# A Householder tridiagonalization that changes engines with the size of the block: sums and panel products from one product with x as weights, x split on GpSimd, panel ends shared

## What was changed

For one and two blocks (`DIRECT`), `x`, a unit column and the panel `WVn` lie side by side in one tile; one float32 product per block, with `x` broadcast as weights, gives the pivot, the norm and the products of the panel. A second product, after those with the matrix, gives the row of the panel; `store_w` moves from GpSimd to VectorE. For three to five blocks the three-way split of `x` moves from VectorE to GpSimd, and the norm and pivot move to VectorE. For up to three blocks (`EARLY`) `ax` and its dot product (the former code, now the helpers `finish_ax` and `dot_ax`) come before the reciprocal. For all sizes `y` is now finished on GpSimd, and its mask is folded into `rax` and `zero_below`. At a panel end GpSimd clears the panel and VectorE copies one of the two transposed halves. Indentation is shortened here.

```diff
-WVn = sb("WVn", [P, 2 * PW, NB])
+WVX = sb("WVX", [P, 2 * PW + 2, NB])
+units, x, WVn = WVX[:, 0, :], WVX[:, 1, :], WVX[:, 2:2 * PW + 2, :]
...
+EARLY = 3
+DIRECT = 2
...
+    def store_w(t, B, s, i):
+      dve.wait_ge(v_stored, 2 * t + 4)
+      dve.wait_ge(gu_ready, t + 1)
+      dve.wait_ge(a_ready, t + 1)
+      STT(out=wcol(B, s, i), in0=vcol(B, s, i), scalar=minus_2a[:, 0:1], in1=minus_gucol(B, s, i), op0=ALU.mult, op1=ALU.subtract).then_inc(w_done, 1)
...
+            def product_of(q):
+              by = c_ps[:, 2:w + 2] if q == 0 else row_ps[:, 0:w]
+              if q:
+                dve.wait_ge(c_ready, t + 1)
+              if n == 1:
+                return rows_sum(VW[:, kb, 0:w], by, corr[:, kb, q:q + 1], prod2[:, kb, q, 0:w])
+              return TT(prod2[:, B, q, 0:w], VW[:, B, 0:w], by.rearrange("p (o n) -> p o n", o=1).to_broadcast([P, n, w]), ALU.mult)
+
...
+
+            dve.wait_ge(x_new, t + 1)
+            if n <= DIRECT:
+              split_x()
+              if not first:
+                store_w(t - 1, B, *((s, i - 1) if i else (s - 1, SEG - 1)))
+            elif n <= C_FIRST:
+              TT(part[:, 0:1], x[:, kb:kb + 1], unit, ALU.mult).then_inc(pivot_ready, 1)
+              rows_sum(x[:, B], x[:, B], part[:, 1:2], junk2[:, B]).then_inc(norm_ready, 1)
               panel_products()
-              split_x()
...
+            has_pair = ch.done(STT(out=pair[:, 0:1], in0=rinv[:, :], scalar=ss_ps, in1=root[:, :], op0=ALU.mult, op1=ALU.add))
+            if n <= DIRECT:
+              dve.wait_ge(w_done, t + 1)
+              has_corr = ch.done(product_of(0))
+            elif n <= C_FIRST:
+              correct()
             if t:
               dve.wait_ge(pivot_sn_ready, t)
+            ch.reach(has_pair)
             TT(sn[:, :], half[:, :], pair[:, 0:1], ALU.mult).then_inc(sn_ready, 1)
-            if n <= C_FIRST:
-              correct()
+            if n == 2:
+              ch.reach(has_corr)
+              has_corr = ch.done(V.tensor_reduce(corr[:, B, 0], prod2[:, B, 0, 0:w], AX, ALU.add))
+            elif n > DIRECT and n <= C_FIRST:
+              sum_correction()
+            if n <= EARLY:
+              dve.wait_ge(av_ready, t + 1)
+              has_summed = ch.done(V.tensor_reduce(summed[:, B], av[:, B, 0:SPLIT], AX, ALU.add))
             dve.wait_ge(sn_ready, t + 1)
             STT(out=v[:, kb:kb + 1], in0=unit, scalar=sn[:, 0:1], in1=x[:, kb:kb + 1], op0=ALU.mult, op1=ALU.add).then_inc(v_ready, 1)
             has_pair = ch.done(STT(out=pair[:, 1:2], in0=sn[:, :], scalar=al_ps, in1=sn[:, :], op0=ALU.add, op1=ALU.mult))
-            if n <= C_FIRST:
-              sum_correction()
+            if n <= EARLY:
+              if n > DIRECT:
+                dve.wait_ge(corr_ready, t + 1)
+              ch.reach(has_summed)
+              finish_ax()
+            if n <= DIRECT:
+              has_row = product_of(1)
+              if n == 1:
+                has_row.then_inc(corr_ready, 1)
+              else:
+                has_row = ch.done(has_row)
             dve.wait_ge(zero_ready, t + 1)
             ch.reach(has_pair)
             TS(pair[:, :], pair[:, :], zero[:, 0:1], None, ALU.max).then_inc(g_ready, 1)
             if n > C_FIRST:
               correct()
+            if n <= EARLY:
+              dot_ax()
+            if n == 2:
+              ch.reach(has_row)
+              V.tensor_reduce(corr[:, B, 1], prod2[:, B, 1, 0:w], AX, ALU.add).then_inc(corr_ready, 1)
             dve.wait_ge(g_ready, t + 1)
             V.reciprocal(rec[:, :], pair[:, :]).then_inc(rec_ready, 1)
             if n > C_FIRST:
               sum_correction()
             dve.wait_ge(rec_ready, t + 1)
             has_r = ch.done(TS(r[:, :], rec[:, 0:1], half[:, 0:1], 4.0, ALU.mult, ALU.mult))
...
+            dve.wait_ge(gs_ready, t + 1)
+            TS(xg[:, B], minus_below[:, B], gs[:, 0:1], None, ALU.mult).then_inc(xg_ready, 1)
...
-            dve.wait_ge(column_ready, 3 * t + 2)
-            ch.step(STT(out=rax[:, B], in0=ax[:, B], scalar=r[:, 0:1], in1=zc[:, B], op0=ALU.mult, op1=ALU.subtract))
-            ch.step(TT(y[:, B], rax[:, B], below, ALU.mult))
-
+              STT(out=rax[:, B], in0=ax[:, B], scalar=r[:, 0:1], in1=below, op0=ALU.mult, op1=ALU.mult).then_inc(rax_ready, 1)
+            dve.wait_ge(xg_ready, t + 1)
+            dve.wait_ge(y_ready, t + 1)
             dve.wait_ge(f_ready, t + 1)
             STT(out=x[:, B], in0=xg[:, B], scalar=f_ps, in1=y[:, B], op0=ALU.mult, op1=ALU.add).then_inc(x_new, 1)
-            ch.step(STT(out=xe[:, B, 0], in0=xg[:, B], scalar=f_ps, in1=y[:, B], op0=ALU.mult, op1=ALU.add))
+            STT(out=xe[:, B, 0], in0=xg[:, B], scalar=f_ps, in1=y[:, B], op0=ALU.mult, op1=ALU.add).then_inc(begun_x, 1)
...
-        dve.wait_ge(saved, (pan + 1) * (16 * SEGS))
         dve.wait_ge(turned, pan + 1)
-        V.memset(VW[:, :, :], 0.0).then_inc(cleared, 1)
-        V.memset(WVn[:, :, :], 0.0).then_inc(cleared, 1)
+        for lo, hi in halves[kb]:
+          V.tensor_copy(WVT[:, lo:hi], psT2[:, lo:hi]).then_inc(turned_out, 1)
...
-            nc.scalar.activation(junk2[:, B], x[:, B], ACT.Square, accum_out=part[:, 1:2]).then_inc(norm_ready, 1)
...
+            if n > C_FIRST:
+              nc.scalar.activation(junk2[:, B], x[:, B], ACT.Square, accum_out=part[:, 1:2]).then_inc(norm_ready, 1)
...
-        for to, ps in ((VWT, psT), (WVT, psT2)):
-          for lo, hi in halves[kb]:
-            copy(to[:, lo:hi], ps[:, lo:hi]).then_inc(turned_out, 1)
+        for lo, hi in halves[kb]:
+          copy(VWT[:, lo:hi], psT[:, lo:hi]).then_inc(turned_out, 1)
...
+            if n <= DIRECT:
+              pe.wait_ge(unit_ready, t + (1 - (NB - DIRECT) * P))
+              pe.wait_ge(v_stored, 2 * t + 2)
+              pe.wait_ge(gu_ready, t)
+              pe.wait_ge(x_new, t + 1)
+              for b in range(kb, NB):
+                last = nc.tensor.matmul(c_ps[:, 0:w + 2], x[:, b:b + 1].to_broadcast([P, P]), WVX[:, 0:w + 2, b], start=(b == kb), stop=(b == NB - 1))
+              last.then_inc(sum_ready, 1)
+            elif n <= C_FIRST:
...
+            if n <= DIRECT:
+              nc.tensor.matmul(row_ps[:, 0:w], units[:, kb:kb + 1].to_broadcast([P, P]), WVn[:, 0:w, kb], start=True, stop=True).then_inc(c_ready, 1)
...
+            if n <= DIRECT:
+              G.tensor_tensor(units[:, kb:kb + 1], ident[:, j:j + 1], ident[:, j:j + 1], ALU.mult).then_inc(unit_ready, 1)
+            else:
+              pool.wait_ge(v_stored, 2 * t + 2)
+              if t:
+                pool.wait_ge(gu_ready, t)
+              G.tensor_tensor(cpart[:, 1, 0:w], WVn[:, 0:w, kb], ident[:, j:j + 1].to_broadcast([P, w]), ALU.mult).then_inc(row_ready, 1)
             pool.wait_ge(x_new, t + 1)
-            G.tensor_tensor(part[:, 0:1], x[:, kb:kb + 1], ident[:, j:j + 1], ALU.mult).then_inc(pivot_ready, 1)
...
+            if n <= DIRECT:
+              pass
+            elif n > C_FIRST:
+              G.tensor_tensor(part[:, 0:1], x[:, kb:kb + 1], ident[:, j:j + 1], ALU.mult).then_inc(pivot_ready, 1)
+            else:
+              pool.wait_ge(begun_x, t + 1)
+              G.tensor_tensor(x_rest[:, B], x[:, B], xe[:, B, 0], ALU.subtract).then_inc(first_x, 1)
+              G.tensor_tensor(xe[:, B, 1], x[:, B], xe[:, B, 0], ALU.subtract).then_inc(second_x, 1)
+              pool.wait_ge(first_x, small + 1)
+              pool.wait_ge(second_x, small + 1)
+              G.tensor_tensor(xe[:, B, 2], x_rest[:, B], xe[:, B, 1], ALU.subtract).then_inc(x_ready, 1)
             G.tensor_tensor(minus_below[:, B], x[:, B], nmask[:, j, 0:n], ALU.mult).then_inc(below_ready, 1)
-            if not first:
+            if not first and n > DIRECT:
               store_w(t - 1, B, n, *((s, i - 1) if i else (s - 1, SEG - 1)))
             pool.wait_ge(sn_ready, t + 1)
             G.tensor_tensor(pivot_sn[:, :], ident[:, j:j + 1], sn[:, :], ALU.mult).then_inc(pivot_sn_ready, 1)
+            pool.wait_ge(zero_ready, t + 1)
+            G.tensor_tensor(zero_below[:, B], nmask[:, j, 0:n], zero[:, 0:1].to_broadcast([P, n]), ALU.mult).then_inc(mask_ready, 1)
             pool.wait_ge(corr_ready, t + 1)
             G.tensor_tensor(column[:, B], A[:, B, t], corr[:, B, 1], ALU.add).then_inc(column_ready, 1)
             pool.wait_ge(column_ready, 3 * t + 1)
-            pool.wait_ge(zero_ready, t + 1)
-            G.tensor_tensor(zc[:, B], column[:, B], zero[:, 0:1].to_broadcast([P, n]), ALU.mult).then_inc(column_ready, 1)
+            pool.wait_ge(mask_ready, t + 1)
+            G.tensor_tensor(zc[:, B], column[:, B], zero_below[:, B], ALU.mult).then_inc(column_ready, 1)
             G.tensor_tensor(scol[:, B], column[:, B], sn[:, 0:1].to_broadcast([P, n]), ALU.mult).then_inc(column_ready, 1)
             pool.wait_ge(column_ready, 3 * t + 3)
...
+            if n > DOT_LAST:
+              pool.wait_ge(pivot_sn_ready, t + 1)
```

(108 more changed lines are left out.)

29 lines of the change are left out of this document (12 added, 17 removed).

## The program it belongs to

```python
deg = jnp.sum(A, axis=0) + jnp.sum(A, axis=1) - jnp.diagonal(A)
d_inv_sqrt = jnp.where(deg > 0, jax.lax.rsqrt(deg), 0.0)
L_norm = d_inv_sqrt[:, None] * (jnp.diag(deg) - A) * d_inv_sqrt[None, :]
_, U = jnp.linalg.eigh(L_norm)
agg = jnp.einsum('mn,bnd->bmd', U.T, features)
h = jax.nn.relu(agg @ W1 + b1)
return jnp.einsum('nm,bmd->bnd', U, h @ W2 + b2)
```

## The kernel as it stood

| what | value |
|---|---|
| median of three runs | 10447.36 us (10437.06 to 10455.26) |
| time of the profiled execution | 10446.82 us |
| its span | 10445.0 us |
| steps of the phase | 1,024, the first near 111 us, the last near 6,981 us |
| TensorE matmul busy | 5873.8 us (56%) |
| VectorE busy | 7800.0 us (75%) |
| ScalarE busy | 3157.5 us (30%) |
| GpSimd busy | 3370.2 us (32%) |
| granted TensorE clock in the phase | 0.50 to 0.53 |

### Profiler output for the unedited kernel

The page is one execution under the profiler, slowest core; times in us unless marked ns, Lnnn a source line. Parts: engine busy times, 40 slices in busy tenths (PEclk is TensorE's granted clock), DMA queues, the critical chain, the costliest instruction groups (busy, mean ns, idle before and its releaser), DMA issues. The chain is left out here.

```text
span 10445.0 us, 277037 instructions
## 1 busy us (share of the span) xinstructions
PE 5873.8 (56%) x90802; PEld 4965.9 (48%) x90802; DVE 7800.0 (75%) x37370; ACT 3157.5 (30%) x13125; POOL 3370.2 (32%) x13882
## 2 busy tenths in 40 slices
PE   5888888887777777666555554430000001027866
PEld 5777877776666676566555444430000000014433
DVE  6777777777777888888888888877888898972122
ACT  2222233333333333333333333330223343511100
POOL 1222333333333344444444444441112243620000
PEclk5555555555555555555555555555555555568988
DMA  0000000000000000000000000000000000000000
GB/s 22 1 1 1 1 1 1 1 1 1 1 1 1 1 1 1 1 1 1 1 1 1 1 1 1 1 3 1 0 0 0 0 0 0 0 0 10 18 16 16
DMA packets 103591, 30.76 MB, mean 3 GB/s; under 512 B 81587, under 2 KB 99763, under 8 KB 102838
## 3 DMA queue, kind: packets, MB, share of 16 engines
q1 hardware_dynamic: 102838, 23.96, 1.0%
HBM read 17.31 MB, written 6.64 MB: 2 GB/s over the span
## 5 line engine op out<-in xcount | busy, mean ns | idle before, releaser
L417 PEld LDWEIGHTS banks<-xe,parts 128*128 128x128 bf16 x78336 | 2499.7, 107 | 243.9 <-DVE xe L225 202.1
L417 PE MATMUL banks<-xe,parts 128*128 128x3 bf16 x78336 | 2388.9, 167 | 182.1 <-DVE xe L225 166.8
L425 PE MATMUL banks<-dots,ones 128*128 128x1 f32 x2048 | 600.4, 362 | 1292.0 <-DVE dots L144 1292.0
L425 PEld LDWEIGHTS banks<-dots,ones 128*128 128x128 f32 x2048 | 512.8, 311 | 1379.4 <-DVE dots L144 1379.4
L1313 PE MATMUL row<-ident,key 128*128 128x128 f32 x48 | 11.8, 428 | 1526.1 <-DVEq L1239 1526.1
L427 PE MATMUL banks<-dots,ones 128*128 128x1 f32 x2048 | 600.1, 362 | 311.4 <-POOL dots L492 285.1
L1313 PEld LDWEIGHTS row<-ident,key 128*128 128x128 f32 x48 | 9.4, 224 | 1530.7 <-DVEq L1239 1530.7
L407 PE MATMUL banks<-cpart,ones 128*128 128x32 f32 (+3 forms) x2048 | 709.1, 447 | 27.2 <-DVE cpart L219 19.9
L427 PEld LDWEIGHTS banks<-dots,ones 128*128 128x128 f32 x2048 | 512.6, 311 | 399.0 <-POOL dots L492 398.4
L477 POOL TENSOR_TENSOR pivot_sn<-ident,sn 128x1 f32<-128x1 f32 x1024 | 196.1, 191 | 1515.8 <-DVE sn L253 1515.8
L380 ACT ACTIVATE WVn<-u,minus_g 128x8 f32<-128x8 f32 (+7 forms) x1024 | 304.8, 298 | 1174.6 <-POOL u L486 1174.6
(11 more groups left out here) (624 smaller groups left out, 15774.1 us busy)
## 6 DMA issues: line engine op xcount, KB each, us to landing
B<-in_adj_dram SPq DMA_DIRECT2D x2, 4096.0 KB, 13.6
B<-in_x_dram SPq DMA_DIRECT2D x8, 512.0 KB, 7.1
out_dram<-B SPq DMA_DIRECT2D x8, 512.0 KB, 6.4
colidx<-index_dram SPq DMA_DIRECT2D x1, 513.0 KB, 3.8
etab_all<-e_row SPq DMA_DIRECT2D x1, 512.5 KB, 3.5
tmp<-scr SPq DMA_DIRECT2D x1, 512.0 KB, 5.1
v_dram<-VW SPq DMA_DIRECT2D x16, 32.0 KB, 2.4
B<-v_dram SPq DMA_DIRECT2D x1, 512.0 KB, 3.8
```

What stands on the lines that cost most here:

```text
L417: last = nc.tensor.matmul(av[:, bo, 0:SPLIT], parts[:, k, bi, bo * P:(bo + 1) * P], xe[:, bi, :], start=(k == 0 and bi == kb), stop=(k == ...
L425: nc.tensor.matmul(f_ps, ones[:, :], dots[:, :], start=True, stop=True).then_inc(f_ready, 1)
```

## On the chip

The edit cost 2.5% of the run time.

The changed kernel took 10703.78 us (median of four, 10700.12 to 10725.93) against 10443.97 us in the same comparison: 1.0252 times as long, 95% interval 1.0234 to 1.027.

A forecast was written before the change was run, and what follows sets the result against it. It took one chain by way of x to bound almost all of the phase; +75 - 15 - 50 - 70 - 20 = -80 us, of which some 30 was kept, gave 10415 us, 8 times in 10 between 10300 and 10520 us.

The forecast's parts named there:

- from `x` to the root: Two and one blocks: 1.29 us before; direct product saves about 0.3 us, but two blocks pay it back in a second product.
- -70 us for two and one blocks: Steps of two and one blocks: direct product and earlier dot product give -0.15 us and -0.4 us a step, -70 us.
- its rival: Two and one blocks: column, scol, u, pivot_u, y on GpSimd end 0.3 us later; about 10510 us; no own chance, slower 0.35.
- Eight and seven blocks, +75 us: Steps of eight and seven blocks: y on GpSimd behind pivot_u and dots2 adds 0.3 us in each of 256 steps.
- Six to four blocks, -15 us: Six to four blocks: y gains perhaps 0.07 us, the split frees VectorE, the norm delays panel products; together -15 us.
- Three blocks, -50 us: Steps of three blocks: dot product issued ahead of the reciprocal shrinks the second half by some 0.4 us, -50 us.
- Panel ends, -20 us: Panel ends: one ScalarE copy less, slower clearing on GpSimd, about +0 to -1 us each, -20 us for 32.

## Review

### Why the prediction was wrong

It expected 10415 us; the kernel took 10703.78, against 10443.97 before.

**Main cause, and the step that failed.** The prediction took it that the direct product (one float32 product per block, with `x` as weights, for the pivot, the norm and the panel) saves 0.3 us of the 1.29 us from `x` to the root at one block and comes out even at two, where it needs a second one. With a dot product some 0.5 us earlier that made -70 us for two and one block. These stages grew by 119 and 10 us. With the direct product and the order that belongs to it taken out alone, the kernel took 10494.27 us, so they cost 209 us of the 260.

The term that was mis-sized is the one from `x` to the root: with the full panel it took 2.13 us at two blocks and 1.69 us at one, 0.83 and 0.40 us more than before where nothing and 0.3 us less had been forecast. The weights were loaded 0.97 and 0.96 us behind `x` instead of 0.67: the second dot product, which still goes first, starts 0.1 us later against `x`, and the direct weights follow its weights by 0.86 us instead of 0.66, with four waits ahead of them. Two of these waits moved away gave 30 us back in the two stages. The product itself took 1.16 us from its first weights to the root at two blocks and 0.73 us at one, where a product of two columns had taken 0.63 us at both; so most of it is the second product, and little is the width.

The dot product did come early, by 0.85 us at two blocks, but little of it was left at `x`. The row's correction, split off and put last on VectorE, lets column, `u`, `pivot_u`, `y` and the second dot product begin late: `x` came 1.88 us behind the dot product instead of 0.87. The prediction named that chain as its rival and gave it 0.3 us. Counted from `rinv`, `x` came 0.16 us later than before at two blocks (3.67 instead of 3.51 us) and 0.23 us earlier at one (3.00 instead of 3.23), so the rival was not the main loss. Against the code of three blocks the chain did cost more: there `x` comes at 3.19 and 2.89 us. With `y` put back on VectorE alone two blocks took 786 us against 785, since the second dot product hangs on the same chain. These shares are read from the traces; only the whole, the two waits and `y` were taken out by themselves.

The Trainium skill, "FP8 and Floating Point Precision", section "TensorE Precision Notes", says that true FP32 takes four passes through the array. The trace lists two weight loads and two matmuls for each float32 product, four and four for the pair, and does not show whether each is two passes. The Trainium skill, "Perfetto Trace Analysis", section "Sequencer-only Instruction (DRAIN, etc)", says that the profiler reports only the execution of such an instruction, not its wait or the propagation. The trace names no wait for the 0.35 us ahead of the direct weights, nor for the 0.20 us with two waits moved: both stand as idle by "issue".

**Eight and seven blocks, +75 us: right in mechanism, too large.** `y` on GpSimd behind `pivot_u` and the second dot product did put `x` 0.28 us later behind `ax` (0.3 forecast), but a step grew by 0.15 us at eight blocks, as the first matrix product followed `x` more closely (1.03 instead of 1.18 us): the second dot product now ran ahead of `x` and no longer between the two. The stages grew by 16 and 24 us; with `y` back on VectorE they fell by 28 and 27.

**Six to four blocks, -15 us: wrong.** They grew by 34, 45 and 48 us. One part is the order on VectorE: at five and four blocks the correction was put ahead of `sn` and waits 0.38 us there for the panel sums; `sn` ahead of it again gave 27 and 23 us back. `y` on VectorE gave 11 us at six. Besides the order, a kernel with the split of `x`, the norm and the pivot back on their former engines took 840 and 779 us at five and four blocks, against 829 and 768 with the order alone. That does not clear the split, since the pivot product stayed behind the row's copy on GpSimd there: `x` to the root took 1.57 us instead of 1.34, while the dot product came 0.16 us earlier. At six blocks the trace shows gaps on VectorE: `sn` follows `pair` by 0.32 instead of 0.24 us, and the dot product follows `ax` by 0.34 instead of 0.20. They were not tested alone. With the direct product out, `y` on VectorE for the large blocks and `sn` first for five and four, these three stages still took 75 us more than before, and the cause of that stays open.

**Three blocks, -50 us: right in sign, with a step missing.** These steps took 34 us less. The dot product, issued ahead of the reciprocal, came 0.43 us earlier, and 0.24 us went back behind it. But with `sn` ahead of the correction again, and the dot product still early, three blocks took 701 us, as much as before. So the gain needed the new order, which the prediction did not count.

**Panel ends, -20 us: right in size, by luck.** With the mean step of a stage taken off, the gap over a panel end shrank from 8.42 to 6.48 us at two blocks and from 41.47 to 40.29 at eight, and grew at five and four; over the 31 ends that is 19 us less. With the direct product out it was 5 us, and 8.53 us at two blocks: most of the gain came with the direct product, not with the copy and the clearing that the prediction counted.

**The sum.** Without the direct product, with `y` on VectorE for six to eight blocks and `sn` first at four and five, the kernel took 10391.09 us, 0.9936 times the kernel before. So what was left of the change, the early dot product with its order on VectorE above all, was a gain at three, two and one blocks (33, 34 and 44 us less than before), and the loss is from the other parts.

### What to carry to other kernels

In a step bound by a chain, count for each result what comes last into it, and on which in-order engines the consumers queue: here, at two blocks, a dot product that came 0.85 us earlier brought `x` no earlier, as the row's correction, which a row of further operations needs, had been moved behind it. Before small vector work is replaced by a float32 product, count the products in a row and what the engine has to wait for ahead of them: one of 66 columns took 0.10 us more than the sums' product of two columns, two in a row took 0.53 us more, and the later start cost 0.30 us. Put an operation that has to wait for another engine behind those that are ready: at five and four blocks that was worth 27 and 23 us. Where an engine would idle between two dependent operations, as at three blocks, the reverse holds, and work that is ready belongs between them (33 us).

### What was not expected of the hardware

- Waits seem to have a price even where they are long met. Two of the four waits taken from between the second dot product and the direct product brought the latter's weights 0.16 us nearer (0.86 to 0.70 us); put ahead of the second dot product, they moved that by 0.06 us. On VectorE, at two blocks, `x` started 0.04 us after the end of `y` before the change, and 0.09 us after it with `y` on GpSimd; with `y` put back on VectorE alone it stayed at 0.09 us. So it is not the other engine; what else differs is the separate waits for `xg`, `y` and the product, which were not tested alone. The order of two waits may count too: `sn` came 0.32 instead of 0.24 us behind `pair` with the same two waits exchanged, and that was not tested alone either.
- A small elementwise operation takes much the same on GpSimd as on VectorE, unless a VectorE product runs beside it: `y` of 128x8 took 0.20 against 0.17 us. The Trainium skill, "GPSIMD Engine Reference", section "Engine selection", calls GpSimd about two times slower for operations with two inputs; for `y` the trace shows no such factor, and by the rows what the move cost at large blocks was the place in the queue, behind `pivot_u` and the second dot product.
- Beside a product on VectorE it is another matter. `x_rest` of 128x5 took 0.15 us on VectorE before. On GpSimd it took 0.20 us with no product beside it, and 0.21, 0.29, 0.38 and 0.46 us in the median beside VectorE's panel product of 80, 160, 240 and 320 columns. The next operation of the same size, beside the reduction that follows the product, took 0.20 us at every width.
